# A relational graph layer: the whole table ahead of the sorted pairs, and 136 sorted supers in place of 140

## The chip, the cores and the metric
The kernel runs on one core of one Trainium2 chip. The metric is the device time of one execution in microseconds (us); the median of three runs is given. A span is the time from the first to the last instruction that the profiler recorded on the core.

## The reference
There are 6250 nodes with 64 features, 200000 edges sorted by their destination, and 16 relations with a 64 x 64 weight each. Every node's features are normalised and clipped at zero; every edge multiplies its source's features by the weight of its relation; the products are summed by destination and added to the input.

```
h = maximum(layernorm(x), 0)
for r in range(16):
    msg = msg + (h[src] * (etypes == r)[:, None]) @ weight[r]
out = x + segment_sum(msg, dst, 6250)
```

## The kernel before
**Two ways for an edge.** The first `S_END` edges are cut into `NS` = 140 *supers* of 896 edges (7 tiles of 128), handled two at a time: a *pair*, 70 of them (`NPR`). All of a pair's edges are first sorted by the range of their source (17 ranges of 384 nodes, 64 places for each range and super), with one-hot matrices and matrix products in place of a sort. The remaining edges are cut into 98 *windows* (`NP`) of 768 edges; for each tile of 128 of these GpSimd fetches 128 finished products by an indirect DMA out of a *table* in memory, 583 tiles in all.

**The table** holds h @ weight[r] for every node and relation (49 tiles of 128 nodes, 1024 numbers a node, about 25.7 MB). Its work is cut into `PIECES` = 127 steps. For two tiles these are five: TensorE turns the two tiles of h (`turns`) and makes four products of 512 columns. ScalarE copies every step's result out of PSUM, in `take_piece` (L612 the turned tile, L619 the products, into a ring of `TRING` = 3 buffers), and issues the write of two tiles (1 MB, L623). The last four steps turn the row indices and keys of the gathered windows (L609 on ScalarE, L1123 on TensorE); VectorE makes these in `gathered_indices` (L800 to L811).

**Sixteen pairs of tiles** (`EARLY`) are made in a loop of their own, with the sort of pair 0 and the first ranks of pair 1 between them. The other 46 steps stand between the chunks of pair 0 of the sorted supers, which for this is cut into five chunks where other pairs have three (`CHUNKS`, `pieces`).

**A sorted pair.** Its sort: ranks of the edges within their range (`sort_ranks`, L1180 and L1186 on TensorE), slots on VectorE (`sort_slots`), a product that puts sources and keys in place (`sort_permute`, L1195), the copy `take_z` (L632), the ranks of edges that found no place (`rank_spilled`), the turned sources (`sort_turn`, L1225; `take_rel`, L639) and the row of the spilled edges (`permute_spilled`, L1219; `take_spilled`, L647). SP writes the turned sources to memory and broadcasts them to all partitions (L440, 544 KB). From these VectorE makes one-hots of the sources (`source_hots`, L953) and, from the keys, of relation and destination (`key_hots`, L963). TensorE gathers the source features (`gather`, L1269: 49 matmuls of 192 columns), ScalarE copies them to SBUF (L683), and TensorE sums them by relation and destination (`sum_sorted`, L1284: 104 matmuls). Every two pairs the sums are multiplied by the weights (`weigh`, L1311) and VectorE adds them to the output (`add_sums`, L983). Pairs are sorted two pairs ahead, their ranks three.

**A gathered window** is summed by `sum_gathered` (L1326, two matmuls recorded for a tile), with one-hots from VectorE (L972).

**The order of fetches** is planned in the program's text: a rough running time (`now`) of TensorE's stream gives a list of marks, semaphore counts with their times. The fetches of tiles (L546) and spilled rows (L533) are spread evenly from `FIRST` to `LAST`, each tied to the mark nearest to its time, at least `LEAST` after the one before. GpSimd waits at each mark, and before the first for the whole table. `place` then puts each window's sum into the first pair that starts 6.4 us of planned time after its last fetch.

**The last supers** (those over 128) are loaded and turned later, at fixed pairs (`TURN_AT` and others).

Of the kernel before, what the change touches and what calls it, by code (L numbers as in the profile page):

```python
# [14 lines left out]
P = 128  # L15
EPS = 1e-5
BANK = 512
# [12 lines left out]
def gnn_program(nc, x, src, dst, etype, weight, out):  # L30
    N, D = x.shape
# [10 lines left out]
    NS, SJ, SQ, SK, SW, GR = 140, 7, 17, 3, 32, 4  # L42
# [27 lines left out]
    TRING = 3  # L70
# [13 lines left out]
    E_PIECES = 1 + 5 * EARLY  # L84
    T_PAIRS = -(-(PIECES - E_PIECES) // SLOTS)
# [3 lines left out]
    STREAM = [(n, c) for n in range(NPR) for c in range(len(CHUNKS[n]))]  # L89


    weigh_at = [1 if n >= T_PAIRS else 4 for n in range(NPR)]
    sum_at = (0, 0, 1, 2)

    def sort_pair(n, c, ahead, first, rest):

        if n == 0:
            return first.get(c)
        return n + ahead if n + ahead < NPR and c == rest else None

    permuted = lambda n, c: sort_pair(n, c, 2, {0: 1, 2: 2}, 0)
    turned = lambda n, c: sort_pair(n, c, 2, {1: 1, 3: 2}, 1)
    spilled = lambda n, c: sort_pair(n, c, 2, {4: 2}, 2)
    ranked = lambda n, c: sort_pair(n, c, 3, {4: 3}, 2)

    spilled_late = lambda n, c: 1 if (n, c) == (0, 1) else None
    ranked_early = lambda n, c: 2 if (n, c) == (0, 2) else None

    def banks_of(n, c):
        return range(*CHUNKS[n][c])  # L110

    def ranges_of(n, c):
        a, b = CHUNKS[n][c]
        return range(2 * a, min(2 * b, SQ))

    def pieces(n, c, some):
        return [k for k in (E_PIECES + SLOTS * n + 10 * c + r for r in some) if n < T_PAIRS and k < PIECES]

# [11 lines left out]
    turned_by = lambda i: 0 if i == 0 else 1 + 5 * (i - 1)  # L130

# [16 lines left out]
    for i, (n, c) in enumerate(STREAM):  # L148
# [6 lines left out]
        now += 0.5 * len(pieces(n, c, range(10)))  # L155
# [6 lines left out]
        now += 0.72 * (c == 0 and n > T_PAIRS)  # L162
# [4 lines left out]
        if n >= 2 and n % 2 == 0 and c == weigh_at[n]:  # L167
            marks += [(now + 0.95, "mid", n // 2), (now + 1.9, "fl", n // 2)]
            now += 1.9
# [3 lines left out]
    FIRST, LAST, LANDED, LEAST = starts[T_PAIRS] - 6.0, now - 24.0, 5.0, 1.0  # L173
# [41 lines left out]
    def gather_bank(u):  # L215
        return u % 2 if u < T_PAIRS * GB else (u - T_PAIRS * GB) % 3
# [10 lines left out]
    with ctx:  # L227
# [134 lines left out]


        def piece_slot(k):
            if k >= T_PIECES:
                return (2, 7, 5)[(k - T_PIECES) % 3]
            return 2 if turns(k) is not None else (7, 5)[product(k)[1] % 2]

        def piece_bank(k):
            if k >= E_PIECES:  # L370
                return ps[piece_slot(k)]
            return ps[4 + turns(k) % 2] if turns(k) is not None else ps[product(k)[1]]

        def piece_before(k):
            return max((j for j in range(E_PIECES, k) if piece_slot(j) == piece_slot(k)), default=-1)
# [200 lines left out]
        def _(act):  # L576
# [26 lines left out]
            def take_piece(k):  # L603

                act.wait_ge(s_tpc, k + 1)
                if k >= T_PIECES:
                    r = k - T_PIECES
                    there, a, b = (row_idx, key_p)[r // 2], r % 2 * (PJ // 2), (PJ // 2, PJ)[r % 2]
                    act.copy(there[:, a:b, :], piece_bank(k)[:, 0:(b - a) * NP].rearrange("p (j s) -> p j s", s=NP)).then_inc(s_tev, 1)  # L609
                elif turns(k) is not None:  # L610
                    i = turns(k)
                    act.copy(hT[0:D * blocks_of(i), i % 2, :], piece_bank(k)[0:D * blocks_of(i), 0:P]).then_inc(s_tev, 1)  # L612
                else:
# [5 lines left out]
                    act.copy(t_out[:, i % TRING, t, half * BANK:(half + 1) * BANK], piece_bank(k)[:, :]).then_inc(s_tev, 1)  # L619
# [38 lines left out]
            for i in range(EARLY):  # L658
                for j in range(5):
                    take_piece(1 + 5 * i + j)  # L660
# [11 lines left out]
                if i == 6:  # L672
                    take_rel(0)

# [19 lines left out]
            for n, c in STREAM:  # L694
                take_messages(n, c)
                for k in pieces(n, c, range(6)):
                    take_piece(k)
# [8 lines left out]
                for k in pieces(n, c, range(6, 10)):  # L706
                    take_piece(k)
                if permuted(n, c):
                    take_z(permuted(n, c))
                if spilled_late(n, c):  # L710
                    take_spilled(spilled_late(n, c))
# [12 lines left out]
        def _(dve):  # L724
# [284 lines left out]
            source_hots(0, 0)  # L1009
            key_hots(0, 0, 6)  # L1010
            source_hots(0, 1)
# [3 lines left out]
            key_hots(0, 6, SQ)  # L1015
            sort_spilled(1)
            spilled_rows(0)
            sort_slots(2)
            sort_values(2)
            sort_ranges(3)  # L1020
            gathered_indices()
            for n in range(NPR):
                ahead, sorting = n + 1 < NPR, n >= 1 and n + 2 < NPR
# [11 lines left out]
                if n + 2 < NPR:  # L1035
                    sort_spilled(n + 2)
# [70 lines left out]
        def _(pe):  # L1107
# [3 lines left out]
            def piece(k):  # L1111


                bank = piece_bank(k)
                if k >= E_PIECES and piece_before(k) >= 0:
                    pe.wait_ge(s_tev, piece_before(k) + 1)
# [8 lines left out]
                elif turns(k) is not None:  # L1125
                    i = turns(k)
                    n = blocks_of(i)
                    if k < E_PIECES and i >= 2:
                        pe.wait_ge(s_tev, turned_by(i - 2) + 1)
                    pe.wait_ge(s_h, chunk_of(2 * i + n - 1) + 1)  # L1130
                    last = pe.transpose(bank[0:n * D, 0:P], h_sb[:, 2 * i:2 * i + n, :].rearrange("p t d -> p (t d)"), ident[:, :])
                else:
                    i, j = product(k)
                    n = blocks_of(i)
                    pe.wait_ge(s_tev, max(turned_by(i) + 1, k - 4 if k < E_PIECES else 0))
# [279 lines left out]
```

## Time and profile before

| what | value |
| --- | --- |
| median of three runs | 1213.05 us (1211.54 to 1215.44) |
| the profiled execution | 1213.18 us, span 1211.4 us |
| TensorE, VectorE, ScalarE, GpSimd busy | 90%, 78%, 37%, 56% |
| mean granted TensorE clock | 0.99 |

The table of busy shares is a mean over the prologue (to 17 us nothing on TensorE), the early table loop (to 74.5 us), pair 0 with the rest of the table (to 119.6 us), the sorted pairs (to about 1198 us) and the output. In the rows, PE is TensorE, PEld its weight loads, DVE VectorE, ACT ScalarE, POOL GpSimd and SP SyncE; a q behind a name is the engine's sequencer, which issues DMAs.

### The profile page before, as it was taken

The numbers are of one execution on the slowest core, as the hardware profiler recorded it, in microseconds if no ns is written. First come the engines' busy times: TensorE is split into PE (matmuls) and PEld (weight loads), VectorE is DVE, ScalarE is ACT, GpSimd is POOL, SyncE is SP. The second block draws the span as 40 slices with busy tenths as digits, with TensorE's granted clock in tenths as the row PEclk, the third lists the DMA queues.
The fourth block names the chain that finished last, engine by engine and source line by source line (L and its number), as shares of the span: only waits on it lengthen the run. The fifth ranks groups of instructions, "written<-read, shape, count | busy, mean of one in ns | idle before, by whom it ended". The sixth has DMA issues, their size and how long they took to land.

```text
span 1211.4 us, 39084 instructions
## 1 busy us (share of the span) xinstructions
PE 1087.6 (90%) x15421; PEld 735.4 (61%) x15421; DVE 941.3 (78%) x2773; ACT 450.2 (37%) x1157; POOL 677.4 (56%) x647
## 2 busy tenths in 40 slices
PE   3988899999989989999989999989998989999897
PEld 1444566666656666666666666666666666666665
DVE  7765687888778887787878788877787788878783
ACT  4865333333333333333333333333333333333332
POOL 2220666666666665566666666666666656566530
PEclk9999999999999999999999999999999999999999
DMA  6786222222222222222212122222222222222211
GB/s 172 299 335 238 59 60 59 50 53 55 59 61 58 59 59 57 60 58 58 59 39 62 54 59 58 59 58 59 60 58 58 59 59 58 59 59 59 58 34 56
DMA packets 41737, 93.67 MB, mean 77 GB/s; under 512 B 14571, under 2 KB 14573, under 8 KB 41556
## 3 DMA queue, kind: packets, MB, share of 16 engines
q1 hardware_dynamic: 13850, 42.12, 10.6%
q0 software_dynamic: 19776, 20.29, 9.4%
q10 hardware_dynamic: 7930, 28.76, 6.1%
q8 instruction: 125, 2.05, 0.7%
q14 instruction: 56, 0.46, 0.1%
HBM read 63.52 MB, written 27.59 MB: 75 GB/s over the span
## 4 chain that ended last, share of the span: by engine, by line
PE 74%; DVE 8%; issue 8%; ACT 4%; another core or an unknown queue 3%; DMA 2%; ACTq 0%; POOL 0%; DVEq 0%; SPq 0%; POOLq 0%
PE ps L1284 33%; PE ps L1269 20%; PE ps L1311 6%; DVE u L963 3%; PE ps L1137 3%; PE ps L1326 3%; PE ps L1195 2%; ACT u L619 2%; PE ps L1219 2%; PE ps L1186 2%; DMA w_cat<-weight 1%; DVE spreadv L875 1%; PE ps L1180 1%; PE ps L1225 1%
## 5 line engine op out<-in xcount | busy, mean ns | idle before, releaser
L546 POOL DMA_INDIRECT u<-table,row_idx x583 | 609.0, 1045 | 419.9 <-PE ps L1284 147.2
L1284 PE MATMUL ps<-u 64*64 64x512 bf16 (+1 forms) x7280 | 472.4, 378 | 21.6 <-issue 17.1
L683 ACT CAST u<-ps 128x384 bf16<-128x384 f32 (+1 forms) x630 | 264.0, 465 | 531.4 <-PE ps L1269 427.1
L963 DVE TENSOR_SCALAR u<-iota_key,z_sb 128x512 bf16<-128x512 f16 x1190 | 362.8, 370 | 79.3 <-PE ps L1284 60.1
L1284 PEld LDWEIGHTS ps<-u 64*64 64x64 bf16 x7280 | 217.5, 107 | 210.5 <-issue 83.6
L1269 PE MATMUL ps<-parts,u 128*128 128x192 bf16 x3430 | 327.5, 247 | 13.1 <-issue 10.2
L1269 PEld LDWEIGHTS ps<-parts,u 128*128 128x128 bf16 x3430 | 276.0, 98 | 42.7 <-issue 39.0
L953 DVE TENSOR_SCALAR u<-u,node_id 128x1152 bf16<-128x1152 f16 (+2 forms) x420 | 185.0, 496 | 0.2
L692 ACT COPY u<-ps 128x512 f32<-128x512 f32 x140 | 75.2, 589 | 87.7 <-remote 46.2
L983 DVE TENSOR_TENSOR accT<-accT,ps 128x32 f32 x238 | 44.7, 188 | 59.8 <-DVE accT L983 20.3
L1311 PE MATMUL ps<-u,w_cat 128*64 128x128 f32 x1120 | 80.2, 278 | 2.9 <-issue 1.3
L829 DVE TENSOR_TENSOR u<-iota_slot,rank 128x896 f16<-128x896 f16 x70 | 76.5, 1092 | 2.4
L1311 PEld LDWEIGHTS ps<-u,w_cat 128*64 128x64 f32 x1120 | 66.4, 136 | 19.1 <-issue 17.4
L1137 PE MATMUL ps<-w_cat,hT 64*128 64x512 f32 x196 | 65.8, 675 | 7.8 <-ACT u L619 7.6
L533 POOL DMA_INDIRECT msg_x<-table,spill_row x35 | 45.9, 1312 | 37.1 <-PE ps L1284 14.0
L1326 PE MATMUL ps<-u 128*64 128x32 f32 x1166 | 55.0, 225 | 10.3 <-issue 9.9
L1326 PEld LDWEIGHTS ps<-u 128*64 128x64 f32 x1166 | 44.3, 137 | 32.3 <-issue 31.3
L849 DVE SCALAR_TENSOR_TENSOR spill_rank<-ps,spill_mask 128x14 f32<-128x14 f32 x70 | 11.7, 167 | 63.7 <-remote 21.7
L619 ACT COPY u<-ps 128x512 f32<-128x512 f32 x98 | 51.6, 600 | 17.4 <-PE ps L1137 16.0
L1195 PE MATMUL ps<-spreadv,u 128*128 128x68 f16 x490 | 28.7, 195 | 23.6 <-DVE spreadv L875 15.5
L835 DVE TENSOR_TENSOR ranks<-ps,ranges 128x238 f32<-128x238 f32 x70 | 27.8, 397 | 24.4 <-PE ps L1186 17.5
L829 DVE TENSOR_TENSOR spill_hot<-iota_slot,spill_rank 128x448 f16<-128x448 f16 x70 | 43.9, 627 | 2.4
(131 smaller groups left out, 672.9 us busy)
## 6 DMA issues: line engine op xcount, KB each, us to landing
u<-rel_dram SPq DMA_DIRECT2D x70, 544.0 KB
table<-u ACTq DMA_DIRECT2D x24, 1024.0 KB, 4.6
u<-table,row_idx POOLq DMA_INDIRECT x583
rel_dram<-rel_row SPq DMA_DIRECT2D x70, 4.2 KB
x_sb<-x SPq DMA_DIRECT2D x2, 448.0 KB
out<-h_sb SPq DMA_DIRECT2D x3, 224.0 KB
out<-h_sb ACTq DMA_DIRECT2D x3, 224.0 KB
msg_x<-table,spill_row POOLq DMA_INDIRECT x35
```

The lines of the kernel that those rows point to most:

```text
L546: pool.indirect_dma_start(out=msg_p[:, b, j, :], out_offset=None, in_=table, in_offset=bass.IndirectOffsetOnAxis(ap=row_idx[:, j, m:m + 1] ...
L619: act.copy(t_out[:, i % TRING, t, half * BANK:(half + 1) * BANK], piece_bank(k)[:, :]).then_inc(s_tev, 1)
L683: act.copy(msg_s[:, u % MB, 0:width, :].rearrange("p q c -> p (q c)"), ps[gather_bank(u)][:, 0:width * ROW]).then_inc(s_gev, 1)
L692: act.copy(agg[:, n % 2 * 2 + a, :], ps[3 + a][:, :]).then_inc(s_aev, 1)
L829: return dve.tensor_tensor(there, places, mine, ALU.is_equal)
L953: last = dve.tensor_scalar(hot[:, part % HRING, k, 0:(there - low) * P], bc[:, b, low * P:there * P], node_id[:, k:k + 1], None, ALU.is_equal)
L963: dve.tensor_scalar(khot[:, v % KR, :], iota_key[:, :], z_sb[:, n % 3, 1, q:q + 1], None, ALU.is_equal).then_inc(s_khot, 1)
L1137: last = pe.matmul(bank[:, :], hT[t * D:(t + 1) * D, i % 2, :], w_cat[t * D:(t + 1) * D, half * R // 2:(half + 1) * R // 2, :].rearrange(" ...
L1269: last = pe.matmul(there, hot[:, part % HRING, t - q * SK, at * P:(at + 1) * P], parts[:, t, :], start=t == blocks[0], stop=t == blocks[-1])
L1284: last = pe.matmul(ps[3 + a][half * D:(half + 1) * D, keys], msg_s[rows, u % MB, q % 2, part * D:(part + 1) * D], khot[rows, v % KR, keys] ...
L1311: last = pe.matmul(target_bank(k)[half * D:(half + 1) * D, 0:GR * SW], w_cat[:, r, :], agg[:, :, r * SW:(r + 1) * SW], start=first, stop=r ...
L1326: last = pe.matmul(target_bank(batch[m])[half * D:(half + 1) * D, sum_place(m)], msg_p[rows, m % PRING, j, :], hot_p[rows, m % PHOTS, j, : ...
```

## The change
The early loop now runs over all pairs of tiles and the four index steps, so that nothing of the table is left for pair 0. `pieces`, the five chunks of pair 0 and the second set of banks for steps go; a step takes its early bank and waits for the copy of the step before it in that bank. The sort of pair 1, and the ranks of pair 2, stand in the early loop after table pairs 18, 19, 22 and 23; pair 2 is sorted in pair 0 as every pair is sorted two pairs ahead. VectorE's work ahead of the pairs is put in another order: the slots of pair 1 come first, the indices after pair 1's spilled ranks. `NS` becomes 136, which makes 68 pairs, 34 weighings, 102 windows and 611 gathered tiles. The first pair's gather waits for all table steps. The plan of the fetches starts at the time 0 of the stream (it was 6 us before pair 1), with `LEAST` 0.7 in place of 1.0.

```diff
-    NS, SJ, SQ, SK, SW, GR = 140, 7, 17, 3, 32, 4
+    NS, SJ, SQ, SK, SW, GR = 136, 7, 17, 3, 32, 4
...
-    EARLY, SLOTS = 16, 50
...
-    CHUNKS = [((0, 2), (2, 4), (4, 6), (6, 8), (8, GB)) if n < T_PAIRS else ((0, 3), (3, 6), (6, GB)) for n in range(NPR)]
+    CHUNKS = ((0, 3), (3, 6), (6, GB))
...
+    permuted = lambda n, c: sort_pair(n, c, 2, 0)
+    turned = lambda n, c: sort_pair(n, c, 2, 1)
+    spilled = lambda n, c: sort_pair(n, c, 2, 2)
+    ranked = lambda n, c: sort_pair(n, c, 3, 2)
...
+    def piece_bank(k):
+
+        return k - T_PIECES if k >= T_PIECES else 4 + turns(k) % 2 if turns(k) is not None else product(k)[1]
+
+    def piece_before(k):
+        return max((j for j in range(k) if piece_bank(j) == piece_bank(k)), default=-1)
...
-    FIRST, LAST, LANDED, LEAST = starts[T_PAIRS] - 6.0, now - 24.0, 5.0, 1.0
+    FIRST, LAST, LANDED, LEAST = 0.0, now - 24.0, 5.0, 0.7
...
@@ ScalarE
-            for i in range(EARLY):
-                for j in range(5):
-                    take_piece(1 + 5 * i + j)
+            for i in range(PAIRS + 1):
+                for k in range(1 + 5 * i, min(6 + 5 * i, PIECES)):
+                    take_piece(k)
...
+                if i == 18:
+                    take_z(1)
+                if i == 19:
+                    take_rel(1)
+                if i == 22:
+                    take_spilled(1)
...
             for n, c in STREAM:
                 take_messages(n, c)
-                for k in pieces(n, c, range(6)):
-                    take_piece(k)
...
@@ VectorE
-            source_hots(0, 0)
-            key_hots(0, 0, 6)
-            source_hots(0, 1)
             sort_slots(1)
             sort_values(1)
             sort_ranges(2)
-            key_hots(0, 6, SQ)
+            source_hots(0, 0)
+            key_hots(0, 0, 8)
+            source_hots(0, 1)
             sort_spilled(1)
+            gathered_indices()
+            key_hots(0, 8, SQ)
             spilled_rows(0)
-            sort_slots(2)
-            sort_values(2)
-            sort_ranges(3)
-            gathered_indices()
             for n in range(NPR):
-                ahead, sorting = n + 1 < NPR, n >= 1 and n + 2 < NPR
+                ahead, sorting = n + 1 < NPR, n + 2 < NPR
...
@@ TensorE
-                if k >= E_PIECES and piece_before(k) >= 0:
+                if piece_before(k) >= 0:
                     pe.wait_ge(s_tev, piece_before(k) + 1)
...
-            for i in range(EARLY):
-                for j in range(5):
-                    piece(1 + 5 * i + j)
+            for i in range(PAIRS + 1):
+                for k in range(1 + 5 * i, min(6 + 5 * i, PIECES)):
+                    piece(k)
...
+                if i == 18:
+                    sort_permute(1)
+                if i == 19:
+                    rank_spilled(1)
+                    sort_turn(1)
+                if i == 22:
+                    permute_spilled(1)
+                if i == 23:
+                    sort_ranks(2)
...
-                if n == T_PAIRS and c == 0:
+                if n == 0 and c == 0:
                     pe.wait_ge(s_tev, PIECES)
...
                 gather(n, c)
-                for k in pieces(n, c, range(6)):
-                    piece(k)
```

## Rows read from the trace of the kernel before

**Rows 1.** The page, parts 1 and 4: busy times, and the last chain by engine.
```profile
PE 1087.6 (90%) x15421; PEld 735.4 (61%) x15421; DVE 941.3 (78%) x2773; ACT 450.2 (37%) x1157; POOL 677.4 (56%) x647
...
PE 74%; DVE 8%; issue 8%; ACT 4%; another core or an unknown queue 3%; DMA 2%; ACTq 0%; POOL 0%; DVEq 0%; SPq 0%; POOLq 0%
```
**Rows 2.** Busy time by stretch: PE, PEld, DVE, ACT, POOL, then clock, DMA share, GB/s.
```profile
74.00:119.56 45.56, 39.64 (x291) 19.02 (x292) 21.67 (x61) 26.72 (x63) 0.00 (x0) 1.00 0.66 257
119.56:135.80 16.24, 13.01 (x155) 7.78 (x152) 10.18 (x29) 5.79 (x15) 9.27 (x10) 0.89 0.22 58
135.80:1154.30 1018.50, 936.60 (x14094) 648.67 (x14091) 816.76 (x2476) 352.90 (x945) 635.13 (x600) 0.99 0.22 58
```
**Rows 3.** Groups, 135.8 to 1154.3 us: count, busy us and mean ns, idle before.
```profile
L1326 PE MATMUL ps<-u 128*64 128x32 f32 x1116 | 52.8, 225 | 10.3 <-issue 9.9
...
L1326 PEld LDWEIGHTS ps<-u 128*64 128x64 f32 x1116 | 42.4, 137 | 31.4 <-issue 30.4
```
**Rows 4.** TensorE in order of time: start us, us, instruction, count, idle before.
```profile
119.56 1.65 PE L1269 MATMUL ps<-parts,u 128*128 128x192 bf16 x18
121.14 0.52 PE L1284 MATMUL ps<-u 64*64 64x512 bf16 x8
...
135.84 0.28 PE L1180 MATMUL ps<-ranges,tri 128*128 128x238 f16 x1
...
1154.26 0.28 PE L1180 MATMUL ps<-ranges,tri 128*128 128x238 f16 x1
...
1176.16 1.09 PE L1311 MATMUL ps<-u,w_cat 128*64 128x128 f32 x16
...
1178.27 0.27 PE L1156 MATMUL ps<-ident,excess_max 128*1 128x128 f32 x1
```
**Rows 5.** ScalarE in order of time, early loop and the end of the table.
```profile
46.41 0.39 ACT L632 COPY z_sb<-ps 64x34 f32<-64x34 f32 x2 [0.44 <-ACT u L619]
...
61.74 2.05 ACT L619 COPY u<-ps 128x512 f32<-128x512 f32 x4 [1.24 <-DMA table<-u]
...
71.81 0.37 ACTq L623 DMA_DIRECT2D table<-u  x1
...
74.47 0.37 ACTq L623 DMA_DIRECT2D table<-u  x1
...
116.12 0.34 ACTq L623 DMA_DIRECT2D table<-u  x1
...
117.10 0.78 ACT L609 COPY key_p<-ps 128x294 f32<-128x294 f32 x2
```
**Rows 6.** Busy time by stretch, 55 to 72 us: columns as in rows 2.
```profile
55.00:72.00 17.00, 16.17 (x70) 8.11 (x68) 16.86 (x18) 13.35 (x30) 10.37 (x10) 1.00 1.02 389
```
**Rows 7.** The chain that ended last, in order of time: start us, us, what.
```profile
54.50 7.16 DMA table<-u
```
**Rows 8.** VectorE in order of time: key one-hots, first and last of the indices.
```profile
75.19 2.97 DVE L963 TENSOR_SCALAR u<-iota_key,z_sb 128x512 bf16<-128x512 f16 x11
...
101.32 0.94 DVE L800 TENSOR_REDUCE min_p<-dst_p 98x1 f32<-98x768 int32 x1
...
106.35 0.62 DVE L811 TENSOR_SCALAR dst_p<-dst_p,min_p 98x768 f32<-98x768 int32 x1
```
**Rows 9.** GpSimd: the fetches as a group, 135.8 to 1154.3 us; first and last.
```profile
L546 POOL DMA_INDIRECT u<-table,row_idx x568 | 594.0, 1046 | 361.6 <-PE ps L1284 146.5 <-issue 81.4 <-remote 53.3
...
122.34 1.16 POOL L546 DMA_INDIRECT u<-table,row_idx  x1 [51.28 <-DMA table<-u]
...
1167.09 0.94 POOL L546 DMA_INDIRECT u<-table,row_idx  x1 [0.30 <-issue]
```
**Rows 10.** TensorE in order of time, in pair 1, where it waits.
```profile
129.59 0.32 PE L1269 MATMUL ps<-parts,u 128*128 128x192 bf16 x2 [0.85 <-issue]
...
131.03 0.91 PE L1269 MATMUL ps<-parts,u 128*128 128x192 bf16 x9 [0.47 <-issue]
```

More of the change, by code:

```diff
@@ L77, in gnn_program, with sort_pair @@
     ROUND = 1.5 * 2.0 ** 23
-    EARLY, SLOTS = 16, 50
     T_PIECES = 1 + 5 * (PAIRS - 1) + 2 * (NT - 2 * (PAIRS - 1))
     PIECES = T_PIECES + 4
-    E_PIECES = 1 + 5 * EARLY
-    T_PAIRS = -(-(PIECES - E_PIECES) // SLOTS)
-    CHUNKS = [((0, 2), (2, 4), (4, 6), (6, 8), (8, GB)) if n < T_PAIRS else ((0, 3), (3, 6), (6, GB)) for n in range(NPR)]
-    STREAM = [(n, c) for n in range(NPR) for c in range(len(CHUNKS[n]))]
-    weigh_at = [1 if n >= T_PAIRS else 4 for n in range(NPR)]
-    sum_at = (0, 0, 1, 2)
[L95 to L107, printed above, removed]
+    CHUNKS = ((0, 3), (3, 6), (6, GB))
+    STREAM = [(n, c) for n in range(NPR) for c in range(len(CHUNKS))]
+    weigh_at = 1
+    sum_at = (0, 0, 1, 2)
+    def sort_pair(n, c, ahead, at):
+        return n + ahead if n + ahead < NPR and c == at else None
+    permuted = lambda n, c: sort_pair(n, c, 2, 0)
+    turned = lambda n, c: sort_pair(n, c, 2, 1)
+    spilled = lambda n, c: sort_pair(n, c, 2, 2)
+    ranked = lambda n, c: sort_pair(n, c, 3, 2)
     def banks_of(n, c):
-        return range(*CHUNKS[n][c])
+        return range(*CHUNKS[c])
     def ranges_of(n, c):
-        a, b = CHUNKS[n][c]
+        a, b = CHUNKS[c]
         return range(2 * a, min(2 * b, SQ))
-    def pieces(n, c, some):
-        return [k for k in (E_PIECES + SLOTS * n + 10 * c + r for r in some) if n < T_PAIRS and k < PIECES]
     def turns(k):
@@ L161, in gnn_program @@
                 marks.append((now, "agg", last_n * SQ + min(2 * b + 2, SQ)))
-        now += 0.72 * (c == 0 and n > T_PAIRS)
+        now += 0.72 * (c == 0 and n > 0)
         for us, job, which in ((0.22, permuted, "z"), (0.4, turned, "relT"), (0.31, spilled, "xz"), (0.45, ranked, "ranked")):
@@ L166, in gnn_program @@
                 marks.append((now, which, job(n, c) + 1))
-        if n >= 2 and n % 2 == 0 and c == weigh_at[n]:
+        if n >= 2 and n % 2 == 0 and c == weigh_at:
             marks += [(now + 0.95, "mid", n // 2), (now + 1.9, "fl", n // 2)]
@@ L618, in take_piece @@
                     half, t = j // n, j % n
-                    act.copy(t_out[:, i % TRING, t, half * BANK:(half + 1) * BANK], piece_bank(k)[:, :]).then_inc(s_tev, 1)
+                    act.copy(t_out[:, i % TRING, t, half * BANK:(half + 1) * BANK], ps[piece_bank(k)][:, :]).then_inc(s_tev, 1)
                     if j == 2 * n - 1:
@@ L1342, in _ @@
                     turn_last((TURN_AT, KEY_TURN_AT).index(n))
-                if ranked_early(n, c):
-                    sort_ranks(ranked_early(n, c))
                 if i:
                     sum_sorted(*STREAM[i - 1])
-                for k in pieces(n, c, range(6, 10)):
-                    piece(k)
                 for m, at in zip(sums_in[n], sum_at):
```

34 lines of the change are left out of this document (7 added, 27 removed).

## The prediction
> **What bounds the kernel now.** I read the page first: TensorE is busy 90% of the span, VectorE 78%, GpSimd 56%, ScalarE 37%, and the chain that ended last lies 74% on TensorE and only 8% on VectorE [rows 1]. That is a mean over different stages, so I cut the span where the stages change [rows 2]. Up to 74.5 us sixteen pairs of node tiles go into the table. From there to 119.56 us pair 0 of the sorted supers is interleaved with the other 46 table steps; from 119.56 us on there are only sorted pairs, gathered windows and weighing. In the long stretch of 1018.5 us TensorE is busy 936.6 us (92%) and VectorE 816.8 us (80%), with no table work left. So a pair taken away there is worth its TensorE time, and what is added on VectorE or GpSimd is off the path as long as they keep 20% and 38% idle.
>
> The table phase looks different. There the rows of ScalarE go round in 2.66 us for a pair of tiles (issue at 71.81, next issue at 74.47): four copies out of PSUM, one of the turned tile, one issue, with no idle time but the issue itself [rows 5]. The DMA engines are full as well: share 1.02 and 389 GB/s from 55 to 72 us [rows 6]. TensorE isn't what limits there.
>
> **One price for each piece of the stream.** The ranks of a pair are made once a pair: at 135.84 us in pair 1 and at 1154.26 us in pair 66 [rows 4], so 65 pairs took 1018.4 us. Two other kinds of work lie in that time. Gathered tiles: the line has 1116 matmuls, two for a tile, so 558 tiles; weight loading sets their pace, busy 42.4 plus idle 31.4 us [rows 3], 0.132 us a tile (by the matmuls themselves, 52.8 plus 10.3, it is 0.113). Weighing: from 1176.16 to 1178.27 us, 2.11 us [rows 4], 33 times. So a pair is (1018.4 - 73.7 - 69.6) / 65 = 13.46 us, all waits and drops of the clock included.
>
> **The table moved ahead of the pairs.** It adds eight pairs of tiles, one single tile and the four index steps to the early loop. Count on ScalarE from the issue at 74.47 us [rows 5]: eight more rounds of 2.66 give 95.75. Pair 1's sort now adds its three copies there: take_z costs 0.4 (its two instructions at 46.41 us), the other two are one smaller copy each, 0.4 together by the same row: 96.55. TensorE's part of that sort and the VectorE steps ahead of it lie beside ScalarE's copies. The broadcast of pair 1's sorted sources to all partitions (544 KB by SP) now falls into this phase too. The one of pair 0 did so before, and ScalarE then stood 1.24 us for a table write, at 61.74 us [rows 5]; I take that wait once more: 97.79. The last tile has half a round, 1.45: 99.24. From its issue to the end of the index copies it was 116.12 to 117.10 + 0.78, 1.76 us: 101.0. The stream starts with that, since its first gather waits for the last table step.
>
> The bounds of this term: without the ring wait 99.8. The longest landing seen was 7.16 us, of the write issued at 54.50 [rows 7]; if all landed so late, each of the three buffers would be held for copies of 2.06 and 7.2 us, a round would take 3.1 us, and eight rounds 3.5 us more than without waits: 103.3. I take the middle, as 389 GB/s carry a write of 1.05 MB every 2.70 us [rows 6], hardly slower than ScalarE's round.
>
> VectorE must have made the indices, pair 0's one-hots and pair 1's sort by then. Its index work is nine instructions, 101.32 to 106.97 us, 5.7 us, and key one-hots cost 2.97 / 11 = 0.27 us each with GpSimd quiet [rows 8]. In the new order they follow pair 1's spilled ranks, which TensorE makes after table pair 19 at 74.47 + 4 x 2.66 + 0.4 = 85.5 us. So the indices are ready near 93 us, the rest of the keys near 95.5, and the index steps on TensorE ask for them at about 98. That hides them by some 5 us; if this cover went, each us late would be a us of the path. On SP the load of the window bases waits for these indices, and behind it stands only pair 2's write, which isn't due before pair 0. The stream's new wait for the last step holds up everything on TensorE; that is the 101.0 itself.
>
> Here the Trainium skill speaks against the change: "DMA: Bandwidth & Descriptors", Specifications, gives HBM about 358 GB/s for a core. By that, an estimate, a table write of 1.05 MB could not come faster than every 2.93 us, and the 8.5 of them would add 2.3 us to the sum. The trace disagrees, with 389 GB/s over 17 us [rows 6]; the measurement decides.
>
> **What that saves.** Before, the first pure pair (pair 1) starts at 119.56 us [rows 4]. After, pair 0 starts at 101.0. So 18.56 us go from the start, and 68 pairs stand behind it where there were 69 (and one last bank of pair 0, 0.52 us at 121.14): -13.46 and -0.52. One weighing fewer: -2.11. The edges of the four supers (3584) go to the gathered windows: 78144 in place of 74560, so 102 windows of 768 in place of 98, and 611 tiles in place of 583: 28 x 0.132 = +3.70. The bounds of that are 3.2 and, if every tile had to be waited for by its fetch, 28 x 1.35 = 38 (below).
>
> Costed at nothing: four more windows of VectorE work (one compare and one addition each), hidden by its idle fifth, and by the index rows at most 4 x (0.94 + 0.62) = 6.2 us without it; 28 more fetches and one spilled fetch less on GpSimd, 1.046 + 0.30 us each [rows 9], hidden by its idle time, and without that cover they'd cost up to 36 us; the last supers (8 where there were 12) are loaded and turned as before. The fetch plan is also closer: 645 fetches over 880 planned us (1.36) where it was 618 over 901 (1.46). The plan runs 1.17 times too fast (15.67 us a pair against some 13.3), so real spacing goes from 1.70 to 1.60 us, still over 1.35. They begin when the last table write has landed, 116.12 to 122.34, 6.2 us after its issue before, so at 105.4 us now, some four marks late; the first window is summed in pair 2, after 127 us, so this is hidden.
>
> Sum: -18.56 - 13.46 - 0.52 - 2.11 + 3.70 = -30.95 us. The profiled execution took 1213.18 us (span 1211.4 and 1.8 around it), and the median is 1213.05, so both give the same: **1182 us**.
>
> **Rivals.** *The first pairs run worse* (1188). Pair 1 took 16.74 us before (119.56 to 135.84 + 0.46), 3.3 over the price, with idle time put down to issue at 129.59 and 131.03 us [rows 10]. If both of the first two pairs now pay it, while table writes still land, that is +3.3; with a start at its upper bound, 103.3 in place of 101.0 (+2.3), it is 1187.8. For it: the stream's first instructions now meet the last table writes and then the first fetches. Against: before, the fetches (from 122.34 us) and pair 1 met in the same way, and it cost 3.3 once.
>
> *The first stall goes* (1179). The forecast takes a mean pair out of a stream that holds pair 1's 3.3 us, so it carries them over once. If pair 0 starts clean, with its one-hots long made and no fetch beside it until 105.4 us, the time is 1182.2 - 3.3 = 1178.9. Against: before, too, the one-hots of the first half of pair 1 were made before it began.
>
> *GpSimd's fetches become the bound* (slower). They are now 611 and 33 before the last, and they start at 105.4 us. Before, the last gathered fetch began at 1167.09, 44.3 us before the end [rows 9]. The end is then 105.4 + 644 s + 44.3 for a spacing s, over 1211.4 from s = 1.65 us; at 1.70 it would be 1244 with what lies around the span. For it: fetches aren't all alike, 1.16 us at 122.34 and 0.94 at 1167.09. Against it: mean plus issue is 1.35, and most idle time before a fetch is for TensorE's mark, not its own. The Trainium skill names a mechanism for it in "SBUF — State Buffer", Who interferes with whom: some VectorE operations take the port that GpSimd shares, for a whole instruction, and fetches issued by GpSimd wait. By that, denser fetches would lengthen. The trace agrees weakly, since fetches do differ, but from 0.94 to 1.16 us here and not by whole runs of VectorE.
>
> *A pair is worth less.* If waits and drops of the clock stay with the stream and only busy TensorE time goes, the pair's price falls by the idle time of rows 2, (1018.5 - 936.6) / 65 = 1.26 us, for two pairs 2.5: 1184.7. This lies inside the forecast's own range.
>
> **Chances.** Forecast with a cheaper pair 0.64, first pairs worse 0.16, first stall gone 0.13, GpSimd 0.03, no change worth measuring by something unseen 0.02, the rest elsewhere. The likeliest case alone reaches 1180 to 1187 by its bounds (start 99.8 to 103.3, tiles 3.2 to 3.7, pair 2.5 less). The range takes in the neighbours: 1176 to 1194. What can be told from no change is 0.3%, 3.6 us. Only GpSimd's case is slower, so: faster 0.95, same 0.02, slower 0.03.
>
> **What would show it.** First gather of pair 0 at 101 us, preceded by a copy of the index keys on ScalarE; ScalarE's issues every 2.66 us from 72 to 96 us with one wait for a table write; the first fetch near 105 us; ranks every 15.6 to 15.8 us in the stream (13.46 + 1.06 + 9 tiles of 0.132 = 15.7); GpSimd's idle time still ended by TensorE. Wrong would be: TensorE or ScalarE waiting for VectorE at the index steps, issues further apart than 2.8 us, gathered sums that wait for a fetch, or a period over 16.

## The result: 1233 us, 1.7% longer, where 1182 was forecast

The changed kernel takes 1233.11 us (median of nine runs, 1227.5 to 1237.33), the kernel before 1213.34 us beside it (ten runs, 1207.86 to 1215.44): ratio 1.0169, 95% interval 1.0145 to 1.0193. The profiled execution took 1231.88 us with a span of 1230.1 us. The chips used below differ by up to 1.6% (the kernel before took 1196 to 1215 us on them), so kernels are compared by their ratio to the kernel before on the same chip.

The page of the changed kernel: busy time of each engine with instruction counts, the chain that ended last, and three of its groups (count, busy us and mean ns, idle us before).

```profile
PE 1089.6 (89%) x15079; PEld 728.3 (59%) x15079; DVE 916.4 (75%) x2711; ACT 439.0 (36%) x1128; POOL 702.9 (57%) x674
...
PE 77%; issue 9%; DVE 4%; ACT 4%; another core or an unknown queue 3%; DMA 2%; ACTq 0%; POOL 0%; SPq 0%; DVEq 0%; POOLq 0%
...
L526 POOL DMA_INDIRECT u<-table,row_idx x611 | 639.2, 1046 | 416.2 <-PE ps L1268 145.5
L1268 PE MATMUL ps<-u 64*64 64x512 bf16 (+1 forms) x7072 | 473.8, 380 | 33.6 <-issue 29.8
...
L1268 PEld LDWEIGHTS ps<-u 64*64 64x64 bf16 x7072 | 212.3, 107 | 228.5 <-issue 106.8
```

TensorE executes 342 instructions fewer than in [rows 1] and is busy 2 us longer. The idle time before its sums is mostly put down to "issue": the profile shows no semaphore whose arrival ended it. L1268 is the line of the sums that was L1284 before, L1253 the gather (L1269), L526 the tile fetch (L546), L1155 the ranks (L1180).

The prologue went as forecast. TensorE in order of time: the first gather, then the ranks of the first and of the last pair that are 63 pairs apart.

```profile
100.52 2.92 PE L1253 MATMUL ps<-parts,u 128*128 128x192 bf16 x18 [0.78 <-ACT key_p L589]
...
127.26 0.28 PE L1155 MATMUL ps<-ranges,tri 128*128 128x238 f16 x1
...
1172.24 0.28 PE L1155 MATMUL ps<-ranges,tri 128*128 128x238 f16 x1
```

ScalarE in order of time, the end of the early loop: a table issue, the last half round with its wait for an earlier table write, the copies of the indices.

```profile
93.18 0.37 ACTq L603 DMA_DIRECT2D table<-u  x1
...
96.17 0.37 ACTq L603 DMA_DIRECT2D table<-u  x1
97.60 1.07 ACT L599 COPY u<-ps 128x512 f32<-128x512 f32 x2 [1.47 <-DMA table<-u]
...
99.71 0.75 ACT L589 COPY key_p<-ps 128x306 f32<-128x306 f32 x2
```

GpSimd in order of time: the first fetch and the last gathered fetch.

```profile
104.25 1.16 POOL L526 DMA_INDIRECT u<-table,row_idx  x1 [35.69 <-PE ps L1253]
...
1186.67 0.94 POOL L526 DMA_INDIRECT u<-table,row_idx  x1 [0.90 <-remote]
```

The stream starts at 100.5 us (forecast 101.0), the first fetch at 104.25 (105.4), one table write was waited for at length, 1.47 us (1.24). The loss is behind that: 63 pairs take 1172.24 - 127.26 = 1044.98 us, 16.59 us each (the *period*), where 15.7 was forecast and [rows 4] gives 15.67. That is 0.9 us a pair, 56 us in all, which covers the miss of 51 us.

A stretch of sums in a pair in the middle shows what the loss looks like. TensorE in order of time:

```profile
703.40 1.97 PE L1268 MATMUL ps<-u 64*64 64x512 bf16 x28
705.70 0.46 PE L1268 MATMUL ps<-u 64*64 64x512 bf16 x4 [0.32 <-issue]
707.16 0.46 PE L1268 MATMUL ps<-u 64*64 64x512 bf16 x4 [1.01 <-issue]
```

GpSimd in the same stretch:

```profile
704.11 0.94 POOL L526 DMA_INDIRECT u<-table,row_idx  x1 [0.31 <-issue]
705.35 1.04 POOL L526 DMA_INDIRECT u<-table,row_idx  x1 [0.30 <-issue]
```

TensorE stands for 0.32 us up to 705.70, just behind the first fetch (it ends at 705.05), and for 1.01 us up to 707.16, around the end of the second (706.39), in the middle of sums whose operands are there. Call a gap of over 0.3 us before an instruction that waits for no semaphore at all a *bare gap*. Between 150 and 1000 us the matmul rows of TensorE hold 66 bare gaps and the rows of its weight loads 182, 26 and 94 us; before they were 41 and 145, 18 and 73 us. A stall often shows in both rows: as stretches of time they make 190 and 99 us, before 150 and 77. VectorE and ScalarE have none in either kernel. (The profile's "issue" is wider than this. It also holds gaps before instructions whose semaphore had come long before.)

TensorE's mean granted clock fell too, from 0.990 to 0.978 of full speed. If all of the clock's shortfall were lost time, it would be 12.1 us of the span before and 27.1 after; so, as an estimate from these figures, up to 15 us of the longer stream can be the clock's.

**The fetch train.** Both spans can be written as the first fetch, plus the fetches times their mean spacing, plus a tail. Before: 122.34, 616 spacings of 1.696 us, tail 44.3 [rows 9]. After: 104.25, 643 of 1.683, tail 43.4. The train leaves 18.1 us earlier and runs 0.013 us denser (-8 us), but it has 27 spacings more: 27 x 1.696 = 46. Together +19 us, as measured (1230.1 - 1211.4 = 18.7). This is bookkeeping: fetches wait for TensorE's marks, so a slower stream also spaces them out. What slows the stream, the experiments show.

### The profile page after: what moved, and what is told of

Read it like the earlier page. It is cut to its first block, busy times and chain, and to the rows that moved or that the text cites. A ratio compares the mean times of both kernels' runs of the same rounds, so it can differ in the third digit from the quotient of the medians.

```text
span 1230.1 us, 38318 instructions
## 1 busy us (share of the span) xinstructions
PE 1089.6 (89%) x15079; PEld 728.3 (59%) x15079; DVE 916.4 (75%) x2711; ACT 439.0 (36%) x1128; POOL 702.9 (57%) x674
## 4 chain that ended last, share of the span: by engine, by line
PE 77%; issue 9%; DVE 4%; ACT 4%; another core or an unknown queue 3%; DMA 2%; ACTq 0%; POOL 0%; SPq 0%; DVEq 0%; POOLq 0%
PE ps L1268 35%; PE ps L1253 21%; PE ps L1295 6%; PE ps L1310 3%; PE ps L1170 2%; PE ps L1112 2%; ACT u L599 2%; PE ps L1161 2%; DVE u L943 2%; PE ps L1194 2%; DMA w_cat<-weight 1%; DMA table<-u 1%; PE ps L1155 1%; ACT u L678 1%
## 5 line engine op out<-in xcount | busy, mean ns | idle before, releaser
L526 POOL DMA_INDIRECT u<-table,row_idx x611 | 639.2, 1046 | 416.2 <-PE ps L1268 145.5
L1268 PE MATMUL ps<-u 64*64 64x512 bf16 (+1 forms) x7072 | 473.8, 380 | 33.6 <-issue 29.8
L669 ACT CAST u<-ps 128x384 bf16<-128x384 f32 (+1 forms) x612 | 258.0, 465 | 566.9 <-PE ps L1253 477.5
L943 DVE TENSOR_SCALAR u<-iota_key,z_sb 128x512 bf16<-128x512 f16 x1156 | 350.5, 368 | 110.2 <-PE ps L1268 78.5
L1268 PEld LDWEIGHTS ps<-u 64*64 64x64 bf16 x7072 | 212.3, 107 | 228.5 <-issue 106.8
L1253 PE MATMUL ps<-parts,u 128*128 128x192 bf16 x3332 | 329.8, 251 | 18.9 <-issue 16.6
L1253 PEld LDWEIGHTS ps<-parts,u 128*128 128x128 bf16 x3332 | 273.1, 99 | 52.7 <-issue 49.8
L933 DVE TENSOR_SCALAR u<-u,node_id 128x1152 bf16<-128x1152 f16 (+2 forms) x408 | 178.1, 492 | 0.0
L1295 PE MATMUL ps<-u,w_cat 128*64 128x128 f32 x1088 | 76.7, 278 | 2.7 <-issue 1.2
L1310 PE MATMUL ps<-u 128*64 128x32 f32 x1222 | 58.4, 225 | 13.1 <-issue 13.0
L829 DVE SCALAR_TENSOR_TENSOR spill_rank<-ps,spill_mask 128x14 f32<-128x14 f32 x68 | 11.4, 168 | 77.4 <-issue 40.6
L1310 PEld LDWEIGHTS ps<-u 128*64 128x64 f32 x1222 | 47.5, 137 | 36.0 <-issue 33.9
L1112 PE MATMUL ps<-w_cat,hT 64*128 64x512 f32 x196 | 62.6, 666 | 2.4 <-ACT u L599 2.1
L513 POOL DMA_INDIRECT msg_x<-table,spill_row x34 | 42.8, 1259 | 35.0 <-PE ps L1268 13.3
L855 DVE TENSOR_TENSOR spreadv<-ranges,vals 128x476 f16<-128x476 f16 x68 | 44.0, 647 | 0.0
```

The lines of the kernel that those rows point to most:

```text
L526: pool.indirect_dma_start(out=msg_p[:, b, j, :], out_offset=None, in_=table, in_offset=bass.IndirectOffsetOnAxis(ap=row_idx[:, j, m:m + 1] ...
L669: act.copy(msg_s[:, u % MB, 0:width, :].rearrange("p q c -> p (q c)"), ps[gather_bank(u)][:, 0:width * ROW]).then_inc(s_gev, 1)
L933: last = dve.tensor_scalar(hot[:, part % HRING, k, 0:(there - low) * P], bc[:, b, low * P:there * P], node_id[:, k:k + 1], None, ALU.is_equal)
L943: dve.tensor_scalar(khot[:, v % KR, :], iota_key[:, :], z_sb[:, n % 3, 1, q:q + 1], None, ALU.is_equal).then_inc(s_khot, 1)
L1112: last = pe.matmul(bank[:, :], hT[t * D:(t + 1) * D, i % 2, :], w_cat[t * D:(t + 1) * D, half * R // 2:(half + 1) * R // 2, :].rearrange(" ...
L1253: last = pe.matmul(there, hot[:, part % HRING, t - q * SK, at * P:(at + 1) * P], parts[:, t, :], start=t == blocks[0], stop=t == blocks[-1])
```

## The experiments

The theory after the result: each fetch costs TensorE time, so the number of fetches sets the period, and GpSimd's idle time is no cover for them. The rivals: the moved table or the order of instructions lengthens the pairs; GpSimd or the transfers themselves are full; the fetches only have a bad place.

**table_only and supers_only: the change in two halves.**

```diff
-    NS, SJ, SQ, SK, SW, GR = 136, 7, 17, 3, 32, 4   (table_only: the changed kernel with)
+    NS, SJ, SQ, SK, SW, GR = 140, 7, 17, 3, 32, 4
```
```diff
-    NS, ... = 140, ...   LEAST = 1.0                (supers_only: the kernel before with)
+    NS, ... = 136, ...   LEAST = 0.7
```

> The changed kernel with 140 supers: the table moved ahead and its plan of fetches (from time 0, at least 0.7 apart), but 583 tiles and 70 pairs as before. Theory 1 (the extra time per pair comes with denser fetches, 9.5 for a pair where it was 9.0): few more fetches for a pair than before, so the period stays near 15.7 us and the time is 1213 - 5 = 1208. Theory 2 (the order and plan that came with the moved table slow each pair, however many fetches): the period is 16.5 as in the changed kernel, and the time is about 1213 - 5 + 68 x 0.85 = 1266.

> The kernel before with 136 supers, LEAST 0.7 so that its plan closes: 68 pairs, 611 tiles, the table still beside pair 0. Theory 1 (denser fetches, here denser still, as they start later): the period is 16.5 or more and the time is 1213 - 25 + 66 x 0.85 = 1244. Theory 2 (moved table and its plan): the period stays at 15.75 and the time is 1213 - 25 = 1188.

Measured: 0.9848 (0.9807 to 0.989), 1194.3 us, for the moved table alone; 1.0292 (1.0241 to 1.0343), 1248.91 us, for the 136 supers alone. Theory 1 of both expectations holds; the moved table gains more than its 5 us. First and last gathered fetch, in table_only:

```profile
105.58 1.16 POOL L526 DMA_INDIRECT u<-table,row_idx  x1 [37.26 <-DMA table<-u]
...
1147.34 0.95 POOL L526 DMA_INDIRECT u<-table,row_idx  x1 [0.30 <-issue]
```

and in supers_only:

```profile
120.54 1.16 POOL L546 DMA_INDIRECT u<-table,row_idx  x1 [50.97 <-DMA table<-u]
...
1203.67 0.94 POOL L546 DMA_INDIRECT u<-table,row_idx  x1 [0.98 <-remote]
```

The spacings are (1147.34 - 105.58) / 616 = 1.691 and (1203.67 - 120.54) / 643 = 1.684 us. The moved table gains 18 us and the four supers lose 37; the start of the train and the number of fetches account for both.

**no_fetch, pe_shift, apart, free: is it the fetches, the code's place, or GpSimd's wait?**

```diff
-  pool.indirect_dma_start(out=msg_p[:, b, j, :], ...)     (no_fetch)
-  pe.wait_ge(s_gp[m % PRING], 16 * fetched(m))
```
```diff
+  for _ in range(40):                                      (pe_shift, TensorE ahead of the stream)
+      pe.nop(nofuse=True)
```
```diff
   pool.wait_ge(done[which], count)                         (apart)
+  pool.nop(nofuse=True)
```
```diff
-  fetch_at_mark()                                          (free, tiles only)
+  fetches.pop(0)
```

> The changed kernel without the 611 fetches of gathered tiles and without TensorE's wait for them (the gathered products are left out: it sums what lies in the buffer); the marks, the sums and the spilled fetches stay. Theory 1 (TensorE's idle time without a named wait comes from GpSimd's fetches): most of that idle time goes, the period falls from 16.6 to about 15.3 us or under and the time to some 1150. Theory 3 (it comes from the supply or layout of TensorE's own instructions): the period stays at 16.5 and the time within 1% of 1233.

> The changed kernel with 40 instructions that do nothing on TensorE ahead of the stream, so that all its later instructions lie elsewhere in its queue. Theory 3 (layout of instructions): the time moves by more than 0.5%, either way. Theories 1 and 2: 1233 to 1235, as 40 such instructions cost at most 2 us.

> The changed kernel with each mark's wait on an instruction of its own that does nothing, ahead of the fetch, so that the fetch itself no longer stands waiting. Theory W (TensorE is starved while a fetch that is already handed to GpSimd waits for its semaphore; the stalls begin when a fetch ends and end when the next starts): the stalls go, the period falls from 16.6 towards 13.4 + 1.2 = 14.6 us, the time to some 1100. Theory F (each fetch costs TensorE or the loop of marks about 1.69 us of time between fetches, wherever the wait stands): 1233 or slightly more, spacing 1.69 to 1.75.

> The changed kernel without marks for the 611 tiles: GpSimd fetches whenever the ring of 8 windows has room. Theory W: waits remain, once for a window instead of once for a tile, so most stalls go: under 1150. Theory F (a fetch costs TensorE a stall of its own): the same number of fetches, so the period stays at 16 to 17 us and the time within 2% of 1233. If the marks themselves hold the fetches at 1.69 us (a loop between marks and TensorE), spacing falls to 1.35 and the time to about 1150.

Measured: no_fetch 0.8428 (0.8393 to 0.8464), period 13.41 us, not one bare gap on TensorE, although its 34 spilled fetches, one for two pairs, are indirect too; it fell further than the 1150 us expected. pe_shift 1.0169 (1.0125 to 1.0212): a shift of all later instructions by 40 changes nothing. apart 1.0556 (1.0512 to 1.06): with one empty instruction more a fetch the stalls did not go, against theory W. The spacing went from 1.683 to 1.759 us, 0.076 x 643 = 49 us in all, and the bare gaps from 66 and 182 to 100 and 208; why an empty instruction on GpSimd adds to them isn't shown. free 1.4763 (1.473 to 1.4797), which no theory expected: without marks the fetches go out back to back, 19 or 20 in a row, and that is the worst of all. GpSimd in free, two fetches of such a burst and its last:

```profile
594.21 0.95 POOL L526 DMA_INDIRECT u<-table,row_idx  x1 [0.30 <-issue]
595.46 0.95 POOL L526 DMA_INDIRECT u<-table,row_idx  x1 [0.30 <-issue]
...
599.22 0.95 POOL L526 DMA_INDIRECT u<-table,row_idx  x1 [0.30 <-issue]
```

TensorE in the same burst, and behind it:

```profile
594.21 0.32 PE L1253 MATMUL ps<-parts,u 128*128 128x192 bf16 x1 [1.05 <-issue]
595.63 0.32 PE L1253 MATMUL ps<-parts,u 128*128 128x192 bf16 x1 [1.11 <-issue]
597.71 0.32 PE L1253 MATMUL ps<-parts,u 128*128 128x192 bf16 x1 [1.75 <-issue]
598.44 0.32 PE L1253 MATMUL ps<-parts,u 128*128 128x192 bf16 x1 [0.41 <-issue]
...
603.33 0.48 PE L1253 MATMUL ps<-parts,u 128*128 128x192 bf16 x2 [0.92 <-issue]
...
604.21 3.03 PE L1268 MATMUL ps<-u 64*64 64x512 bf16 x32
```

TensorE runs one matmul in 0.7 to 2.1 us, and it waits for nothing named; behind the burst 32 come in a row. The stalls trail the fetches: GpSimd's last fetch of the burst ends at 600.17 us, TensorE's gaps at 603.33. In 28 of the 32 bursts of 19 or 20 fetches the last bare gap ends 0.9 to 3.5 us behind the last fetch, and in all of them the first begins 2.4 us or more behind the start of the first. In the changed kernel, too, bare gaps don't lie on the fetches themselves: a fetch runs on GpSimd in 47% of their time, and in 63% of the whole stretch. So the marks are no ornament: they space the fetches. Not all of the 1.4763 is stalls: TensorE's mean granted clock in free is 0.776. It was 0.56 from 584 to 600 us, with TensorE busy for 6.1 of these 16 us, and 0.50 (its lower level, 1.2 GHz) from 600 to 604.

**table_144 and table_148: the number of fetches the other way.** The changed kernel with `NS` 144 and 148.

> The changed kernel with 144 supers: 72 pairs, 36 weighings, 93 windows, some 555 tiles. If the stream is bound by the spacing of fetches, 1.69 us each, it ends 28 x 1.69 = 47 us earlier than with 140 (1194): 1147, unless TensorE's own work stops it, 72 pairs of 13.4 + 0.5 us from 100 us on and 30 us at the end, 1130. If a pair costs 13.46 us and a tile 0.13, as predicted: 1194 + 25 = 1219.

> The changed kernel with 148 supers: 74 pairs, 88 windows, 527 tiles. If fetches bind at 1.69 to 1.72 us each: 28 fetches fewer than with 144 take off some 48 us less what TensorE's own floor gives back; its floor is 74 pairs of 13.39 + 0.5 us behind 100 us and 30 at the end, 1158. So 1155 to 1165, no longer much under 144 supers (1165.5). If a fetch costs TensorE 0.24 us wherever it stands: 1165.5 + 2 x 13.4 - 28 x 0.24 = 1186.

Measured: 0.9616 (0.9589 to 0.9644), 1165.51 us, between the 1147 and the 1219 that the two accounts gave, and 0.9584 (0.9547 to 0.962), which by the kernel before's 1213 us is 1163, inside the first account's 1155 to 1165. Two and four pairs more than in table_only, with 27 and 54 fetches fewer, are faster. Busy time of PE, PEld, DVE, ACT and POOL from 200 to 1000 us, then clock, DMA share and GB/s, in the changed kernel:

```profile
200.00:1000.00 800.00, 719.86 (x10517) 488.91 (x10516) 610.40 (x1849) 262.74 (x705) 501.48 (x473) 0.98 0.22 55
```

in the kernel before:

```profile
200.00:1000.00 800.00, 734.98 (x11065) 509.09 (x11065) 643.22 (x1953) 277.52 (x742) 500.54 (x470) 0.99 0.22 57
```

and in table_148:

```profile
200.00:1000.00 800.00, 765.11 (x12308) 545.75 (x12301) 716.50 (x2169) 314.44 (x838) 479.19 (x453) 1.00 0.24 61
```

In the same 800 us GpSimd makes 473, 470 and 453 instructions, and TensorE 10517, 11065 and 12308: the fetches are nearly as many, while TensorE does up to 17% more. At 148 supers the bare gaps are down to 2 and 9 (17 and 61 at 144) and the period to 13.93 us, 0.5 over that without fetches; what more supers would save in stalls is nearly used up (144 to 148 moves the ratio by 0.003, less than the width of either interval). table_148 is the fastest complete version.

**fetch_32, pool_busy, twos_140, thin_136: what of a fetch costs?**

```diff
-  out=msg_p[:, b, j, :], ... ap=row_idx[:, j, m:m + 1]     (fetch_32)
+  out=msg_p[0:32, b, j, :], ... ap=row_idx[0:32, j, m:m + 1]
```
```diff
-  pool.indirect_dma_start(out=msg_p[:, b, j, :], ...)     (pool_busy, with no_fetch's edit)
+  pool.memset(nat["src_p"][:, :], 0.0)...
```
```diff
-  fetch_at_mark()                                          (twos_140, on table_only)
+  (fetch_at_mark if j % 2 == 0 else lambda: fetches.pop(0))()
```
```diff
+  if j == PJ - 1:                                          (thin_136)
+      continue
```

> The changed kernel (136 supers) whose fetches take 32 rows of a tile in place of 128 (the other 96 gathered products of each tile are left out). Theory N (a fetch as such stops TensorE, by its issue on GpSimd): the fetch still takes most of its 1.05 us, and the period stays over 16 us, 1225 or more. Theory R (it is the rows: descriptors and their transfers): the fetch gets shorter, idle time of TensorE falls to a quarter of its 3.2 us a pair over the kernel without fetches, and the time is about 1023 + (1233 - 1023) / 4 = 1075.

> The kernel without fetches (gathered products left out), but at each of the 611 marks GpSimd fills a buffer of 128 x 768 float32 that nobody needs, 0.7 to 0.8 us of work. If a busy GpSimd alone slows the stream (through VectorE, or through what GpSimd's work shares with other engines): 1060 or more. If it takes an indirect DMA to stop TensorE: within 1% of the 1023 us without fetches.

> The table moved ahead with 140 supers (1194 us), but only every second tile of a window waits for a mark, so fetches come in twos, 1.25 us apart, with twice the space behind them. The same 583 fetches and the same mean spacing. Theory B (fetches close behind one another are what stops TensorE, as in the run without marks): 1194 + at least 583/2 x 0.3 = 1280 or more. Theory N (each fetch costs the same wherever it stands): 1194 within 1%.

> The changed kernel (136 supers, the table ahead) with the last tile of each window not fetched: 509 fetches of tiles in place of 611 (a sixth of the gathered products is left out); all sums and all of TensorE's work stay. If fetches bind by their spacing, some 8.0 a pair leave TensorE nearly free, as with 148 supers (7.9 a pair, 13.9 us): period 13.7 to 14.2 us, ratio to the kernel before 0.87 to 0.90. If each fetch costs TensorE a fixed 0.34 us (the changed kernel's mean): period 13.4 + 7.5 x 0.34 = 15.9, ratio 0.99.

Measured: fetch_32 1.0224 (1.0176 to 1.0271): a quarter of the rows costs as much as all. (It moves a quarter of the bytes in as many packets, 32 a fetch in GpSimd's queue.) twos_140 1.0264 (1.0225 to 1.0303), against 0.9848 for the same fetches one at a time: fetches in twos cost 4% more. By the kernel before's 1213 us it is 1245, between theory N's 1194 and theory B's 1280. thin_136 0.9347 (0.9322 to 0.9371): 102 fetches fewer save 0.082 of the kernel before against the changed kernel, some 100 us or 0.98 us each, where 0.34 (the mean price in the changed kernel) or 1.69 (the spacing) had been expected; neither simple account holds; the prices at other densities (below) rise with the density of the fetches. pool_busy 1.0496 (1.0455 to 1.0538) is slow for another reason: TensorE has no bare gap, but waits for VectorE. VectorE's key one-hots in pool_busy, 150 to 1150 us:

```profile
L944 DVE TENSOR_SCALAR u<-iota_key,z_sb 128x512 bf16<-128x512 f16 x1003 | 432.9, 499 | 7.1 <-DVE win_x L846 5.2 <-PE ps L1269 1.6 <-issue 0.3
```

and in no_fetch, 150 to 950 us:

```profile
L939 DVE TENSOR_SCALAR u<-iota_key,z_sb 128x512 bf16<-128x512 f16 x1012 | 280.1, 348 | 7.7 <-PE ps L1264 5.0 <-DVE win_x L841 2.4
```

A busy GpSimd alone makes no bare gaps on TensorE; beside its fills VectorE's one-hots take 499 ns in place of 348.

**pool_plain, sp_plain, in_order: the indirect form, the issuing engine, the addresses.**

```diff
-  pool.indirect_dma_start(out=msg_p[:, b, j, :], ... ap=row_idx[:, j, m:m + 1] ...)
+  pool.dma_start(msg_p[:, b, j, :], table[0:P, :])         (pool_plain)
+  sp.dma_start(msg_p[:, b, j, :], table[0:P, :])           (sp_plain, at the same marks)
+  pool.indirect_dma_start(... ap=in_order[:, 0:1] ...)     (in_order: indices 0 to 127)
```

> Each tile's fetch is a plain transfer of the table's first 128 rows, still issued by GpSimd at the same mark; the gathered windows therefore sum the wrong rows. Theory A (the look-up of rows by index is what takes instructions from TensorE): as without fetches, 0.84 to 0.88 of the kernel before, period near 13.4 to 14 us, no gaps on TensorE without a wait. Theory B (any transfer that GpSimd issues itself does it): about as the changed kernel, 1.00 to 1.03, with about 250 gaps of over 0.3 us on TensorE for which no wait is named. Theory C (the scattered addresses in memory): as A.

> The same plain transfers of 128 rows, at the same marks, but issued by SyncE, whose own writes and broadcasts are put between them by planned time; GpSimd keeps only the 33 spilled fetches. The gathered windows sum the wrong rows. Theory B (it is GpSimd's issuing): period near 13.4 to 14 us, 0.84 to 0.90, few gaps on TensorE. Theory D (any transfer of this size into SBUF at such marks does it, whoever issues it): gaps on TensorE as in the changed kernel and a period over 16 us, 1.00 or more. In between if SyncE's own waits delay fetches, which would then show as gathered sums that wait for a transfer.

> Each tile's fetch is indirect again, with the same kind of instruction as in the changed kernel, but all take one list of indices, 0 to 127 in order, so that they read the same 128 rows that the plain transfers of pool_plain read; the gathered windows sum the wrong rows. If the look-up by index itself is what takes instructions from TensorE: 1.00 to 1.03 of the kernel before, period over 16 us, about 250 gaps on TensorE without a named wait. If it is the scattered addresses in memory: as pool_plain, 0.85 to 0.87, period near 13.4 us, no such gaps.

Measured: pool_plain 0.8549 (0.8527 to 0.8571), sp_plain 0.8575 (0.8553 to 0.8597), in_order 1.0136 (1.0114 to 1.0158). Fetch and sums from 200 to 900 us in pool_plain (count, busy us and mean ns, idle us before):

```profile
L526 POOL DMA_DIRECT2D u<-table x488 | 321.0, 659 | 331.1 <-PE ps L1265 166.4 <-PE ps L1250 94.1 <-PE ps L1292 30.8
...
L1265 PE MATMUL ps<-u 64*64 64x512 bf16 (+1 forms) x5448 | 320.0, 375 | 0.0
```

and in in_order:

```profile
L527 POOL DMA_INDIRECT u<-table,in_order x396 | 432.2, 1091 | 223.0 <-PE ps L1269 81.2 <-issue 69.0 <-remote 30.1
...
L1269 PE MATMUL ps<-u 64*64 64x512 bf16 (+1 forms) x4440 | 298.8, 380 | 24.8 <-issue 23.1 <-DVE u L944 0.3
```

With plain transfers GpSimd makes 488 fetches in these 700 us, more than the 396 of in_order, and the sums have no idle time; the period is 13.41 us, as without fetches, and no bare gap is left. With the same rows read through a list of indices the bare gaps are back (53 and 169) and the period is 16.40 us. So it is the indirect form itself, as GpSimd issues it: not the bytes, not the number of packets (32 a transfer here too), not the scattered addresses, not that GpSimd issues a transfer.

## Why the prediction was wrong

- *The table moved ahead*: right. The first gather came 0.5 us before its time, the indices were done at 92.2 us (forecast 93), as VectorE's row shows, and ScalarE waited for a table write once at length (once more for 0.24 us, at 74.60). The "first pairs run worse" rival didn't occur: pairs 0 and 1 took from 100.52 to the ranks at 127.26 and 0.46 us more, 13.6 us each, with no gathered sums in them yet. It was the "first stall goes" rival that came true, and it was lost in the stream behind. VectorE in order of time, the last index step:

```profile
91.61 0.61 DVE L791 TENSOR_SCALAR dst_p<-dst_p,min_p 102x768 f32<-102x768 int32 x1
```

- *HBM's limit*, from the Trainium skill, "DMA: Bandwidth & Descriptors", Specifications: set aside in the forecast, and rightly; by the windows of the changed kernel 393 GB/s flowed from 55 to 72 us and 376 from 72 to 97, both above 358.

- *"28 more fetches ... hidden by its idle time"*: the step that failed. The cost lies not on GpSimd, where the prediction looked for it and found 38% idle, but on TensorE, which stands in bare gaps beside the fetches: the period is 13.41 us without them, 15.67 before and 16.59 with 27 more. The forecast's own sign of being wrong, a period over 16, came. Even the bound of 36 us without that cover was too low: supers_only lost 36.6 us over the kernel before although two pairs and a weighing went.

- *"Real spacing goes from 1.70 to 1.60 us"*: it went to 1.683. That is not fetches that lag. A pair took 16.59 us where the plan allows some 13.3, and 1.36 planned us stretched by that ratio are 1.70 (before, 1.46 x 15.67 / 13.3 = 1.72, and 1.696 was measured). The fetches came with TensorE's marks as planned, and the stream itself got longer.

- *A pair at 13.46 us and a tile at 0.132*: the two prices were not separate. In no_fetch the weight loads of the gathered sums (L1305 below) take (37.5 + 18.1) / 557 = 0.10 us a tile, and a whole period with its half weighing and 9.3 tiles takes 13.41 us, so a pair alone is 13.41 - 1.06 - 9.3 x 0.10 = 11.4 us. What the forecast charged to a pair above that was the fetches' price; it expected two pairs to take that along, and 27 more fetches to bring none.

- *The GpSimd rival*: its formula, 105.4 + 644 s + 44.3 with s = 1.683, gives 1233.6 us, 3.5 over the measured span (there are 643 spacings, not 644; and at 1.70 with the 1.8 around the span it is 1246, not 1244). As worked out above, that spacing follows from the longer stream. It was given 0.03 since mean plus issue is 1.35 us. The mechanism that it named was another one: by "SBUF — State Buffer", Who interferes with whom, in the Trainium skill, fetches would lengthen where VectorE holds the shared port. They didn't, with 1046 ns in both kernels. What pool_busy shows agrees with it in kind, the other way round: VectorE is slower beside GpSimd's fills.

- *What the trace of before held*: its stream had the same gaps, as in [rows 10] with 0.85 and 0.47 us, in and just behind a run of six fetches (122.34 to 130.21 us) that began 1.2 to 1.5 us apart. They were read as a property of pairs, and no row was asked what else ran at those moments. The group that the forecast did look at, [rows 3], says less: more than half of such idle time stays without fetches (18.1 us for 1114 loads, where it was 31.4 for 1116). The sums' weight loads would have told more. From 200 to 1000 us, in the kernel before and, two lines, in no_fetch:

```profile
L1284 PEld LDWEIGHTS ps<-u 64*64 64x64 bf16 x5304 | 157.7, 107 | 150.8 <-issue 58.1 <-DVE u L963 1.9 <-ACT u L683 0.6
...
L1264 PEld LDWEIGHTS ps<-u 64*64 64x64 bf16 x6240 | 166.6, 107 | 137.6 <-issue 11.0 <-ACT u L665 0.2
...
L1305 PEld LDWEIGHTS ps<-u 128*64 128x64 f32 x1114 | 37.5, 137 | 18.1 <-issue 18.0
```

**What stays open**: by which way an indirect fetch makes TensorE stand. That its instructions come late would fit, but no row shows it. The runs exclude rows, bytes and packets, scattered addresses, a busy GpSimd, plain transfers from either engine, the place of GpSimd's wait and one other place of TensorE's code. Nor is the price split: against no_fetch the changed kernel loses 3.18 us a pair, 163 us in the 850 looked at, and in its matmul rows half of that is idle time (1.67 us a pair against 0.11) and half longer busy time (14.9 against 13.3), some of it the clock's. Nor is it shown how the price of a fetch depends on the distance to the one before; the mean prices over no_fetch's period (0.07 us a fetch at 148 supers, 0.34 in the changed kernel, 1.22 in free with its lower clock) are points, not a law.

## What to carry to other kernels

Idle time on an engine that another one releases is no cover: before pricing added instructions there at nothing, look whether the other engine stands without a named wait while they run or in the few us behind them, and above all try the stretch once without them. In this kernel indirect fetches from GpSimd beside a full TensorE had a price on TensorE that grew with their density, whether they carried 32 rows or 128; there it pays to make them few, full (all 128 rows) and spaced. Where work can be moved between sorted and gathered form, find the balance with two or three sizes on both sides; here the fastest complete kernel lay at 148 supers, 4.2% under the kernel before, on the other side from the change.

## What the runs showed of the hardware

- Indirect fetches by GpSimd make TensorE stand with no wait in the trace: no bare gap without them but for one in two pairs, 190 stretches (99 us in 850) with them, and a period of 16.59 in place of 13.41 us. In bursts 1.25 us apart TensorE ran one matmul in 0.7 to 2.1 us, part of the time at the lower clock, and the gaps ended 0.9 to 3.5 us behind the last fetch in 28 of 32 bursts.
- The effect is there alike for 32 rows or 128 in as many packets (1.0224 and 1.0169), and for scattered or sequential indices (1.0169 and 1.0136); plain transfers of the same size, from GpSimd (659 ns each) or SyncE, have none of it (0.8549 and 0.8575).
- Beside fills by GpSimd VectorE's one-hots took 499 ns, without them and without fetches 348; with the fetches they took 369 ns (150 to 1150 us of the changed kernel).
